# Second attention: the next batch's token transposes and first projections at other steps

### What is the reference?

```python
# latents = output of layer 0 (4, 512, 512); x = ctx (4, 64, 512)
h = jnp.concatenate([x, latents], axis=1)
q = (latents @ q_w + q_b).reshape(b, k_len, NH, DH)
kv = (h @ kv_w + kv_b).reshape(b, p + k_len, NH, DH, 2)
kmat, v = (kv[..., 0], kv[..., 1])
attn = jnp.einsum('bkhd,bnhd->bhkn', q, kmat) / DH
attn = jnp.where(full_mask[:, None, None, :], attn, -jnp.inf)
attn = jax.nn.softmax(attn.astype(jnp.float32), axis=-1)
attn_out = jnp.einsum('bhkn,bnhd->bkhd', attn, v).reshape(b, k_len, H)
attn_out = attn_out @ out_w + out_b + residual
```

### Which lines change?

In all batches but the last, the second group keeps its query projection at steps 0 to 3, spreads the key projection over steps 6 to 9 (before: 6 to 8), and has the context keys at 10 (9). The transposes go to steps 12, 14 and 17 of the second group and 0 of the third, the context's to step 2 (before: 10, 12, 13, 16 and 17 of the second). The third group's projections go to steps 6 to 9, 10 to 13 and 16 to 17 (before: 0 to 3, 6 to 11 and 12 to 13). A wait of TensorE ahead of `nQ0` for `nC` goes too.

```diff
@@ def fillers(c, last):
-    turns = c == 1 and not last
-    spans = ((0, 4), (6, 3), (9, 1)) if turns else ((0, 4), (6, 6), (12, 2))
-    plan = [(s0, n, u) for (s0, n), u in zip(spans, names)]
-    if turns:
-        plan += [(s0, 1, f"nT{k}") for k, s0 in enumerate((10, 12, 13, 16))] + [(17, 1, "nC")]
-    return plan
+    spans, turned = ((0, 4), (6, 6), (12, 2)), []
+    if c == 1 and not last:
+        spans, turned = ((0, 4), (6, 4), (10, 1)), [(12, "nT0"), (14, "nT1"), (17, "nT2")]
+    elif c == 2 and not last:
+        spans, turned = ((6, 4), (10, 4), (16, 2)), [(0, "nT3"), (2, "nC")]
+    return [(s0, n, u) for (s0, n), u in zip(spans, names)] + [(s0, 1, u) for s0, u in turned]
@@ def project (TensorE)
-                        elif kind == "Q0":
-                            wait_apart(pe, (pb_free, at(0, b, USES, use1("nC", last) + 1)))
```

### Where does the old version spend its time?

One profiled execution on the slowest core, in us unless ns is written; L12 is line 12 of the kernel. 1 busy time (PEld: TensorE's weight loads), 2 busy tenths in 40 slices (PEclk: granted clock), 3 DMA queues, 4 the chain that ended last, 5 costly groups with the idle time before them and its releaser, 6 DMA issues.

```text
span 1733.7 us, 23381 instructions
## 1 busy us (share of the span) xinstructions
PE 1586.6 (92%) x7033; PEld 1210.1 (70%) x7033; DVE 986.3 (57%) x1629; ACT 691.5 (40%) x1275; POOL 547.2 (32%) x543
## 2 busy tenths in 40 slices
PE   4788787889999999799999999999987999999998
PEld 4667676667787878676666667666743777887886
DVE  4665656465333343378867886786887564333332
ACT  3433333333111111268837866883876341111110
POOL 3231235510404060434614443461575402212000
PEclk9888989999999999899999999999986999999999
DMA  5001114500101032533322322332331600000011
GB/s 186 5 31 37 60 31 140 205 26 3 46 0 49 0 99 86 193 102 96 115 83 86 124 74 98 90 119 78 101 91 37 212 12 31 18 20 28 0 49 48
DMA packets 60411, 126.19 MB, mean 73 GB/s; under 512 B 9989, under 2 KB 10378, under 8 KB 60322
## 3 DMA queue, kind: packets, MB, share of 16 engines
q1 hardware_dynamic: 53282, 102.13, 18.1%
q0 software_dynamic: 7040, 23.07, 4.4%
HBM read 90.25 MB, written 34.60 MB: 72 GB/s over the span
## 4 chain that ended last, share of the span: by engine, by line
PE 73%; DVE 12%; issue 6%; ACT 5%; DMA 2%; POOL 1%; SPq 0%; DVEq 0%; ACTq 0%; POOLq 0%
PE bank L2227 19%; PE bank L2239 19%; PE bank L2075 6%; DVE RA L1378 4%; PE bank L2111 3%; PE bank L2125 3%; PE bank L2088 3%; PE bank L2134 3%; PE bank L2126 3%; PE bank L2071 2%; PE bank L1873 2%; PE bank L1897 2%; PE bank L1948 1%; DMA RA<-rows_ 1%; PE bank L1937 1%
## 5 line engine op out<-in xcount | busy, mean ns | idle before, releaser
L2239 PE MATMUL bank<-W,RA 128*128 128x512 f32 x1536 | 379.7, 399 | 6.4 <-DVE RA L1378 6.2
L2227 PE MATMUL bank<-RA,W 128*128 (+1 forms) x1536 | 374.8, 396 | 2.9 <-issue 2.3
L2239 PEld LDWEIGHTS bank<-W,RA 128*128 128x128 f32 x1536 | 287.0, 189 | 79.0 <-DVE RA L1378 11.6
L2227 PEld LDWEIGHTS bank<-RA,W 128*128 128x128 f32 x1536 | 287.1, 188 | 75.1 <-issue 6.1
L928 POOL TENSOR_TENSOR RA<-FA,RA 128x512 fp32r<-128x512 f32 (+1 forms) x160 | 224.0, 1405 | 316.5 <-ACT FA L1197 316.0
L1270 ACT ACTIVATE FA<-bank,cols 128x512 f32<-128x512 f32 x128 | 88.1, 688 | 541.7 <-PE bank L2227 541.7
L1775 DVE CAST RA<-FA 128x512 fp32r<-128x512 f32 x128 | 63.1, 493 | 358.3 <-ACT FA L1270 358.3
L1378 DVE TENSOR_TENSOR RA<-FA,RA 128x512 fp32r<-128x512 f32 (+1 forms) x292 | 241.0, 826 | 8.1 <-ACT RA L1017 2.1
L1196 ACT ACTIVATE RA<-bank 128x512 fp32r<-128x512 f32 (+1 forms) x320 | 191.3, 598 | 109.3 <-PE bank L2111 103.8
L1617 DVE TENSOR_REDUCE FA<-bank 128x1 f32<-128x512 f32 x256 | 172.8, 687 | 65.9 <-PE bank L2088 58.0
L1197 ACT ACTIVATE FA<-bank 128x512 f32<-128x512 f32 (+1 forms) x320 | 190.6, 596 | 0.0
(11 more groups left out here) (158 smaller groups left out, 1830.8 us busy)
## 6 DMA issues: line engine op xcount, KB each, us to landing
RA<-k_parts SPq DMA_DIRECT2D x96, 144.0 KB
FA<-after_layer SPq DMA_DIRECT2D x12, 1024.0 KB, 5.9
RA<-q_parts SPq DMA_DIRECT2D x96, 128.0 KB
k_parts<-FA SPq DMA_DIRECT2D x16, 576.0 KB, 3.0
after_att<-FA SPq DMA_DIRECT2D x32, 256.0 KB, 2.0
q_parts<-FA SPq DMA_DIRECT2D x16, 512.0 KB, 2.6
raw<-in_L_xattn_mlp_w_dram POOLq DMA_DIRECT2D x32, 256.0 KB, 3.5
RA<-after_att SPq DMA_DIRECT2D x10, 512.0 KB, 7.5
```

What stands on the lines that cost most here:

```text
L2227: op = pe.matmul(bank[FC1_BANK[i]][:, :], W[:, slot, a, k, i * P:(i + 1) * P], yT_[:, ds(b * (2 * KT * S) + (d * KT + k) * S, S)], start=( ...
L2239: op = pe.matmul(bank[4 + t][:, :], gs[:, a, i, t * P:(t + 1) * P], W[:, slot + 1, d, i, :], start=(i == 0 and a == 0 and d == 0), stop=(i ...
```

### What were the times without the change?

| | |
|---|---|
| median of the timed runs | 1729.59 us |
| profiled execution | 1735.5 us, span 1733.7 us |
| TensorE matmul | 1586.6 us busy, 92% |
| VectorE | 986.3 us, 57% |
| ScalarE | 691.5 us, 40% |
| GpSimd | 547.2 us, 32% |
| mean granted TensorE clock | 0.958 |

### What did the forecast say?

The prediction took TensorE to bound the second attention. Its terms, 13.3 us of new waits plus 6 of clock dips less 8 of gain, made about 11 us slower: 1740.5 us, range 1732 to 1749.

### Did it help?

The edit cost 0.85% of the run time.

The changed kernel takes 1744.35 us (median of 16 runs, 1739.46 to 1753.2) against 1729.78 us for the kernel before (16 runs): 14.6 us more, ratio 1.0085 with a 95% interval of 1.0069 to 1.0101. The profiled executions, 1738.8 us of span after and 1733.7 before, are only 5 us apart, since that of the kernel before was long (1735.5 us against a median of 1729.8) and that of the changed kernel short (1740.65 against 1744.35). Between the first maximum row in the loop and the store of the third batch, though, the changed kernel needs 467.58 us (740.81 to 1208.39) and the kernel before 451.85 us (745.34 to 1197.19), 15.7 us more for the same 1985 matmuls; outside this stretch its profiled execution is 10.6 us shorter.

What follows compares the result with a forecast made beforehand.

Steps and rivals of the forecast that it cites:

- a new wait of 13.3 us: At the fourth group's first scores, TensorE waits 4.4 us more than now in each of three batches, 13.3 us in all.
- 6 us of lower clock: Behind the long waits for the maximum row, clock dips of about 2 us each, say 6 us in all.
- a gain of 8 us: At the moved token transposes, about 4 us of waits and perhaps 4 us of clock come off.
- The main cause: In SyncE's program the next batch's context keys, evicted in step 19, are stored before the fourth group's maximum row moves.
- The size of the wait: At the fourth group's first scores: start at 996.1 where they could start at 991.44, a wait of 4.7 us.
- the landing: From the maximum row's sending to the start of the fourth group's first scores, put at 3.27 us.
- The gain from the moved transposes: In loop batches the token transposes' waits, 5.5 us in sum, should fall to about 1.5 us; perhaps 4 us of clock besides.
- their two stretches of low clock: Behind the first token transpose, 512-column matmuls take 0.63 us instead of 0.40; two such dips, some 2.5 us for one.

### Why was the prediction right, and where a step of it was wrong?

The forecast was 11 us slower, by a new wait of 13.3 us and 6 us of lower clock less a gain of 8 us; the measured loss is 14.6 us (1744.35 us against 1729.78), and 15.9 us in three stretches of equal work, one per batch. Forecast and measurement agree on the cause, a wait for a small row of maxima; the gain did not come.

- **The main cause.** SyncE runs one program in fixed order, and in the third head group it stores the next batch's context keys before it moves the row of maxima that the fourth group's first scores need. The change put those context keys at steps 16 and 17 instead of 12 and 13, so VectorE evicts them in step 19 and the row, ready 5 us earlier, leaves only then. TensorE waits 3.6 us in each of three batches. With the row alone moved ahead of that store the changed kernel took 1726.4 us instead of 1744.35; with the row sent later still, and the wait 7.6 us instead of 3.6, it took 1755.7. This step of the forecast held. The Trainium skill, in "DMA: Bandwidth & Descriptors", section "Anatomy of one DMA — SWDGE (gpsimd) path", says that a transfer's semaphore wait is done on the issuing sequencer before dispatch, and not by the DMA engines. The trace of this kernel, whose transfers SyncE issues, agrees: the row was ready at 987.91 us, but it left at 992.96, 0.53 us behind the store whose wait stands ahead of it in SyncE's program.

- **The size of the wait.** Forecast 4.7 us, measured 3.59. The eviction came where it was expected (991.91, right behind the maximum of step 19), and store and row left 0.52 and 1.05 us after its start. The mis-sized term is mainly the landing: the scores started 3.30 us after the row left in the kernel before (the forecast put 3.27), and 2.51 us after it in the changed one. The other 0.3 us is that TensorE could have started the scores at 991.88 and not at 991.44. The new waits are therefore 10.8 us, not 14, and net of the old ones 10.0 instead of 13.3.

- **The gain from the moved transposes.** Forecast: moved apart, the transposes keep 1.5 of 5.5 us of waiting, and their two stretches of low clock go; 4 us of waits and 4 us of clock. This is the step that failed. The one wait of 1.77 us per batch became two, 0.86 us at the first transpose and 0.91 us at the third (5.3 us in all against 5.5), because both still follow closely behind the eviction that frees their bank. Waits of 0.8 to 1.2 us for the other row of maxima, 3.05 us in all, went away, but new ones for ScalarE's exponentials (3.4 us, from 0.8) and for the joined maxima (2.4 us) took their place: all idle time other than at the fourth group's first scores grew by 1.9 us instead of falling by 4. The low clock near the transposes withheld 4.6 us before and still 3.4 us after. With the late row sent ahead of the context keys' store in both kernels, the old and the new placement took 1726.5 and 1726.4 us; that both are some 3 us under the kernel before comes from the order of the transfers and not from the moves.

- **The clock.** Forecast 6 us more behind the new waits, and 4 us less near the transposes, so 2 us net. Behind each new wait matmuls indeed take 0.63 us instead of 0.40, the lower of the two levels, 1.2 against 2.4 GHz, and these stretches withhold 6.0 us in three batches (2.6, 1.7 and 1.7), the size forecast. It is the relief near the transposes that fell short, 1.2 us instead of 4. TensorE's busy time for the same matmuls grew by 4.0 us. The Trainium skill, in "TensorE: Matmul & The Clock Gate", section "What's actually happening", describes a gate that passes half or all of the clock's pulses by how busy the engine has lately been; the trace agrees, with dips right behind waits of 1.77 (in two batches of three), 3.59 and 7.62 us.

- **The sum.** 10.0 us of net wait for the row, 1.9 us of other idle time and 4.0 us of longer matmuls make the 15.9 us that the three stretches grew. The forecast had 13.3, -4 and +2. That it came within 4 us of the measured time is partly luck: the wait was taken too long by 3.3 us while a gain was counted that did not come.

### What carries over to other kernels?

When a piece of work is moved later, look up who else stands behind its completion in the program of the queue that carries it: here nothing that depends on the context keys was late, but an unrelated small row was. Send what the next stage needs first ahead of any wait for work that isn't needed until later; in this kernel that order alone was worth 17.9 us after the change and some 3 us before it (1729.6 to 1726.5 us). And a wait that is split over two places is not removed: count the waits at all new places before booking the old one as gain (here 5.5 us became 5.3).

### What did the runs show that was not expected?

The same row transfer, sent 0.53 us behind the same store in both kernels, released the scores 3.30 us after it was sent in one and 2.51 us in the other; sent 5.1 us behind that store, it took 1.97 us. What sets the time isn't shown.

In the kernel before, with the row sent first, context keys moved late took the median from 1726.5 to 1744.1 us, with no late row. They leave four steps of the third group without a filler, and TensorE then waited 0.71 and 1.50 us for VectorE. In the one traced execution of that kernel, 1731.5 us long, the clock stayed full behind these waits; in a trace of the kernel with the context keys late and the row not sent first, the same pair of waits was followed by a granted clock of 0.59 and 0.50 in two batches and 1.00 in the third. Six of the ten runs of the former took 1743.2 to 1746.0 us at a mean clock down to 0.952. So fillers seem to keep TensorE from running ahead of VectorE, and most of the loss probably lies in a lower clock that comes in some executions and not in others; none of the six long ones has a trace.
